# Query maxima of the full layer handed on in two halves, with weights loaded in pieces and biases added by TensorE

## The diff under test

Full units only: the maxima of query tiles 0 to 3 are split, transposed and written as soon as they are there, as MS and MT of half 0, and those of tiles 4 to 7 as half 1. The exponential steps are ordered by half instead of by key tile: first all eight key tiles for queries 0 to 511, then all eight for 512 to 1023. An AV group takes one step, of both heads. The EXP acts of half 0 may begin LEAD after the middle of the unit, those of half 1 LEAD after its end. The spread of the last block unit's EXP acts is gone.

Beside that: the zeros are written in the LOAD steps of units 18 to 23. The weights come per expert in pieces of 256 KB, w1 of experts 0 to 5 behind LOAD of units 26 to 31, w2 behind MT of half 1 of units 25 to 30, experts 6 and 7 after the last EXP act. b2 is loaded at the start as one row, POOL takes the output bias off and splits it in three bfloat16 parts (5 operations), and PE adds it as a product of three rows behind each `down`. DVE makes 10 of the 23 copies of w1. YT has 12 buffers instead of 8.

```diff
-NHT, NYB, NYT = 4, 3, 8
+NHT, NYB, NYT = 4, 3, 12
+STAGED = 13
@@ full_layer
-    L.exp_steps = [dict(n=512, mms=[(ALL, 0, (kt * P, P), (a * P, 4, 2 * P, P))])
-                   for kt in range(TT) for a in range(2)]
-    L.exp_acts = [(2 * kt, 2 * kt + 1) for kt in range(TT)]
-    L.av_groups = [dict(last=2 * kt + 1, late=half, mms=[(h, a, 2 * kt + a, (half * 256, 256), "full", kt, half * 256)
+    L.exp_steps = [dict(n=512, mms=[(ALL, 0, (kt * P, P), (a * 512, 1, 0, 512))]) for a in range(2) for kt in range(TT)]
+    L.exp_acts = [(2 * j, 2 * j + 1) for j in range(TT)]
+    L.av_groups = [dict(last=a * TT + kt, late=kt % 2, mms=[(h, odd, a * TT + kt, (odd * P, 256), "full", kt, a * 256)
@@ plan
-        acts += [(max_at[v + 1] + 0.6, 2, "MS", li, u, 0), (max_at[v + 1] + 2.2, 2, "MT", li, u, 0)]
-        first = min(j for j, at in enumerate(beats) if at >= max_at[v + 1] + LEAD - 0.5)
+        half = (max_at[v] + max_at[v + 1]) / 2 if li else max_at[v + 1]
+        for a, at in enumerate((half, max_at[v + 1])[:1 + li]):
+            acts += [(at + 0.6, 2, "MS", li, u, a), (at + 2.2, 2, "MT", li, u, a)]
+        first = min(j for j, at in enumerate(beats) if at >= half + LEAD - 0.5)
...
+            if li and j == TT // 2:
+                first = min(j for j, at in enumerate(beats) if at >= max_at[v + 1] + LEAD - 0.5)
+                i = max(i, first + first % 2)
             for h in (1, 0):
                 acts.append((beats[i], 4, "EXP", li, u, (j, h)))
-                i += 3 if v == UNITS - 1 and h and j in (1, 3) else 1
+                i += 1
@@ sync
+            sp.dma_start(B2R[:], b2.rearrange("e n -> (e n)").unsqueeze(0)).then_inc(s_b2r, 16)
...
-                    if v in (5, 7, 8, 9, 10, 11):
+                    if v >= 2 * UNITS - 6:
+                        load_expert(v - (2 * UNITS - 6), True)
+                    if 2 <= v - UNITS < 2 + len(CHUNKS):
                         ... zeros ...
                 if kind == "MT":
...
+                    if 2 * UNITS - 7 <= v < 2 * UNITS - 1 and k == 1:
+                        load_expert(v - (2 * UNITS - 7), False)
+                if kind == "B2" and k == 5:
+                    sp.wait_ge(s_b2, 5)
+                    for i in range(3):
+                        sp.dma_start(B2S[i:i + 1, :], B2P[i][:]).then_inc(s_b2s, 16)
-            sp.dma_start(WA[:, :, 0:F], w1.rearrange("e h f -> h e f")).then_inc(s_we, 16)
...
             wait_filled(sp, ("EXP", 1, UNITS - 1, LAST_EXP[1]))
+            for e in range(6, E):
+                load_expert(e, True)
+                load_expert(e, False)
@@ scalar
-            for n in range(SLOTS):
+            for n in range(STAGED):
                 e = act.value_load(EJ[0:1, n:n + 1], min_val=0, max_val=E - 1)
                 nc.scalar.copy(W1S[n].unsqueeze(1), WA[:, bass.ds(e, 1), 0:F]).then_inc(s_wc, 1)
@@ vector
+            for n in range(STAGED, SLOTS):
+                e = dve.value_load(EJ[0:1, n:n + 1], min_val=0, max_val=E - 1)
+                nc.vector.tensor_copy(W1S[n].unsqueeze(1), WA[:, bass.ds(e, 1), 0:F]).then_inc(s_wc1, 1)
             for g0, g1 in NORM_GROUPS:
                 for n in range(g0, g1):
-                    e = dve.value_load(EJ[0:1, n:n + 1], min_val=0, max_val=E - 1)
-                    nc.vector.tensor_tensor(yt.unsqueeze(1), YB[n % NYB].unsqueeze(1), WA[:, bass.ds(e, 1), B2_AT:WEXP],
-                                            ALU.add).then_inc(s_ye, 1)
+                    nc.vector.tensor_tensor(yt, YB[n % NYB], RSB[:, n, 0:HS], ALU.add).then_inc(s_ye, 1)
-                    link(nc.vector.tensor_tensor(yt, yt, RSB[:, n, 0:HS], ALU.add))
@@ tensor, down
+                pe.matmul(YB[n % NYB], ONESB[0:3, :], B2S[:].rearrange("r (e n) -> r e n", e=E)[:, bass.ds(e, 1), :],
+                          start=False, stop=True).then_inc(s_y, 1)
```

More of the change, by code:

```diff
@@ L85, in full_layer @@
                   for t in range(TT)]
[L86 to L91 removed]
+    L.exp_steps = [dict(n=512, mms=[(ALL, 0, (kt * P, P), (a * 512, 1, 0, 512))]) for a in range(2) for kt in range(TT)]
+    L.exp_acts = [(2 * j, 2 * j + 1) for j in range(TT)]
+    L.av_groups = [dict(last=a * TT + kt, late=kt % 2, mms=[(h, odd, a * TT + kt, (odd * P, 256), "full", kt, a * 256)
+                                                            for odd in range(2) for h in range(2)])
+                   for a in range(2) for kt in range(TT)]
     L.kinds = ["full"]
@@ L274, in plan @@
     acts += between(ROUTE_STEPS, 2, 0, max_at[2 * UNITS] + 1.5)
-    acts += [(max_at[2 * UNITS] + 9, 9, "B2F", 2, 0, 0)]
+    acts += [(max_at[UNITS + 2] + 10 + 4 * i, 9, "B2", 2, 0, i) for i in range(6)]
     acts += between(POST_STEPS, 2, 1, exp_end[2 * UNITS - 1] + 100, 1)
@@ L341, in build @@
         FB8 = sb("FB8", [P, E])
+        B2R = sb("B2R", [1, E * HS])
+        B2P = [sb(f"B2P{i}", [1, E * HS], BF16) for i in range(3)]
+        B2S = sb("B2S", [3, E * HS], BF16)
         B1C = sb("B1C", [P, E * FC])
@@ L350, in build @@
         NRM = [sb(f"NRM{i}", [P, 2, TT]) for i in range(2)]
-        MS = [sb(f"MS{i}", [P, 2, 3, TT], BF16) for i in range(2)]
+        MS = [sb(f"MS{i}", [P, 6 * TT], BF16) for i in range(2)]
         MT = [sb(f"MT{i}", [6 * TT, P], BF16) for i in range(2)]
@@ L541, in _, with load_expert @@
             sp.dma_start(B1R[:], b1.rearrange("e (c f) -> (e c) f", f=P)).then_inc(s_small, 16)
+            sp.dma_start(B2R[:], b2.rearrange("e n -> (e n)").unsqueeze(0)).then_inc(s_b2r, 16)
+            def load_expert(e, first):
+                if first:
+                    sp.dma_start(WA[:, e, 0:F], w1[e]).then_inc(s_we, 16)
+                else:
+                    sp.dma_start(WA[:, e, W2_AT:WEXP].rearrange("p (c n) -> p c n", c=FC),
+                                 w2[e].rearrange("(c f) n -> f c n", c=FC)).then_inc(s_we, 16)
             def do(kind, li, u, k):
@@ L830, in do @@
                     wait_filled(act, (kind, li, u, k))
-                    wait(act, s_mrow[v % 2], 32 * (v // 2))
-                    nc.scalar.copy(MT[v % 2][:], ps[:].bitcast(BF16)[0:6 * TT, 0:P]).then_inc(s_aread, 1)
+                    (i, used), n = rows_of(v, k), 6 * TT // (1 + li)
+                    wait(act, s_mrow[i], 32 * used)
+                    nc.scalar.copy(MT[i][0:n, :], ps[:].bitcast(BF16)[0:n, 0:P]).then_inc(s_aread, 1)
                 if kind == "SCALE" and (li, u) == (2, 1):
@@ L854, in sorted_columns @@
                                      bias=GC2[:, 1:2], scale=GC2[:, 0:1]).then_inc(s_xte, 1)
-            act.wait_ge(s_we, 16 * (2 + FC))
+            act.wait_ge(s_we, 16 * 2 * E)
             act.wait_ge(s_ej, 1)
@@ L1061, in do @@
                     if k == (0, 0):
-                        wait(dve, s_split, 4 * (v - 1))
+                        wait(dve, s_split, before(NSP, max(v - 1, 0)))
                     n, tiles = st["n"], st["tiles"]
@@ L1285, in scores @@
                     xv = UNITS * xli + xu
-                    if (j, xh) == (0, 1):
-                        pe.wait_ge(s_mrow[xv % 2], 32 * (xv // 2 + 1))
+                    if xh == 1 and j in (0, TT // 2)[:1 + xli]:
+                        i, used = rows_of(xv, 2 * j // TT)
+                        pe.wait_ge(s_mrow[i], 32 * (used + 1))
                     xms = [(e, i, mm) for e in LAYERS[xli].exp_acts[j]
```

95 lines of the change are left out of this document (61 added, 34 removed).

## The computation

```python
x = hidden_states                       # (2, 1024, 128) f32
x = layernorm(x + sparse_attention(x))  # 16 heads of 8, blocks of 64: first and last block attend to all,
                                        # the others to first, last and three neighbouring blocks
# then one transformer layer, full attention (16 heads of 8) and a top-1 mixture of experts
hn = layernorm(x) * g1 + b1_
x2 = x + softmax(q k^T / sqrt(8)) v @ wo + bo
hn2 = layernorm(x2) * g2 + b2_
idx = argmax(hn2 @ gate_w + gate_b)     # 8 experts
moe = relu(hn2 @ w1[idx] + b1[idx]) @ w2[idx] + b2[idx]     # w1 (8,128,512), w2 (8,512,128)
out = layernorm(x + (x2 + moe))
```

## Where the time went without the edit

| what | us |
|---|---|
| three runs | 721.25, 717.55, 724.67; median 721.25 |
| profiled execution, its own time | 721.08 |
| profiled execution, span | 719.3 |
| PE busy, DVE busy, ACT busy, POOL busy | 596.0, 525.2, 474.2, 215.3 |

### Profiler output for the unedited kernel

One profiled execution on the slowest core, in us unless ns is written; L12 is line 12 of the kernel. 1 busy time (PEld: TensorE's weight loads), 2 busy tenths in 40 slices (PEclk: granted clock), 3 DMA queues, 4 the chain that ended last, 5 costly groups with the idle time before them and its releaser, 6 DMA issues.

```text
span 719.3 us, 21053 instructions
## 1 busy us (share of the span) xinstructions
PE 596.0 (83%) x8509; PEld 278.7 (39%) x8509; DVE 525.2 (73%) x844; ACT 474.2 (66%) x959; POOL 215.3 (30%) x449
## 2 busy tenths in 40 slices
PE   4389879887998899889999999999999988129870
PEld 2245656555565543222232222322222222129760
DVE  3565767767577597998889999999999810805665
ACT  3025556664766337889979999779999964286530
POOL 9223531116576200151243132060000041322233
PEclk9556999999999588999999999999999986659995
DMA  3231334442131201111101121111111090061000
GB/s 96 32 46 20 48 51 65 100 85 38 27 41 28 28 8 18 24 24 25 14 11 24 24 25 24 23 14 20 25 20 21 2 301 22 15 176 50 17 24 10
DMA packets 27505, 29.99 MB, mean 42 GB/s; under 512 B 5209, under 2 KB 22526, under 8 KB 27409
## 3 DMA queue, kind: packets, MB, share of 16 engines
q1 hardware_dynamic: 25904, 25.49, 20.4%
q0 software_dynamic: 1504, 3.16, 1.3%
HBM read 9.48 MB, written 6.64 MB: 22 GB/s over the span
## 4 chain that ended last, share of the span: by engine, by line
PE 59%; DVE 20%; issue 10%; ACT 3%; DMA 3%; POOL 2%; DVEq 1%; SPq 1%; ACTq 1%; another core or an unknown queue 0%; POOLq 0%
PE PO L1255 23%; PE RB L1294 20%; DVE NM L1067 11%; PE EX L1302 5%; PE EX L1189 2%; DMA QKT<-QS 2%; PE RB L1332 2%; PE EX L1341 2%; ACT PR L827 1%; PE EX L1175 1%; PE RB L1195 1%; DVE ST L982 1%; PE RB L1269 1%; DVEq L1108 1%; DVE PR L1129 1%
## 5 line engine op out<-in xcount | busy, mean ns | idle before, releaser
L1067 DVE TENSOR_REDUCE NM<-RB 128x1 f32<-128x1024 f32 (+2 forms) x416 | 422.9, 1063 | 91.1 <-PE RB L1294 80.4
L827 ACT ACTIVATE PR<-EX 128x512 f32<-128x512 f32 x736 | 390.6, 583 | 122.4 <-PE EX L1302 114.7
L1294 PE MATMUL RB<-QKT 48*64 48x128 bf16 (+4 forms) x1600 | 242.7, 318 | 32.8 <-DVE NM L1067 18.4
L1255 PE MATMUL PO<-PR,VB 128*32 128x128 f32 (+1 forms) x4160 | 257.8, 340 | 7.2 <-issue 6.4
L1302 PE MATMUL EX<-QKT 51*64 51x128 bf16 (+4 forms) x2048 | 244.0, 277 | 9.2 <-issue 4.0
L1255 PEld LDWEIGHTS PO<-PR,VB 128*32 128x32 f32 x4160 | 95.5, 112 | 129.2 <-ACT PR L827 75.0
L1294 PEld LDWEIGHTS RB<-QKT 48*64 48x64 bf16 (+1 forms) x1600 | 71.5, 109 | 169.8 <-DVE NM L1067 86.7
L1302 PEld LDWEIGHTS EX<-QKT 51*64 51x64 bf16 (+1 forms) x2048 | 84.6, 109 | 37.4 <-ACT PR L827 26.8
L743 POOL COPY VB<-VST 128x128 f32<-128x128 f32 (+1 forms) x64 | 18.5, 290 | 160.3 <-PE PO L1255 154.5
L753 POOL CAST MS<-NM 128x16 bf16<-128x16 f32 x32 | 6.3, 197 | 199.5 <-DVE NM L1067 160.3
L769 POOL DMA_INDIRECT out_dram<-PR,IDS x23 | 22.6, 984 | 57.3 <-DVE PR L1129 52.4
(11 more groups left out here) (192 smaller groups left out, 437.8 us busy)
## 6 DMA issues: line engine op xcount, KB each, us to landing
QKT<-QS SPq DMA_DIRECT2D x64, 192.0 KB
sorted_rows<-ZERO SPq DMA_DIRECT2D x5, 514.0 KB, 10.0
QS<-in_L_ffn_w_dram SPq DMA_DIRECT2D x1, 2048.0 KB
QS<-in_L_ffn_w_dram SPq DMA_DIRECT2D x4, 512.0 KB
QKT<-sorted_rows SPq DMA_DIRECT2D x5, 256.0 KB, 6.0
QS<-sorted_rows SPq DMA_DIRECT2D x2, 516.0 KB, 6.4
QKT<-MT SPq DMA_DIRECT2D x64, 6.0 KB
X<-_attn_hidden_states_dram SPq DMA_DIRECT2D x2, 384.0 KB, 3.8
```

What stands on the lines that cost most here:

```text
L827: nc.scalar.activation(PR[:, at % RING, h, 0:n], bank(key)[:, 0:n], ACT.Exp).then_inc(s_aread, 1)
L1067: nc.vector.tensor_reduce(NM[v % 2][:, h, tiles[0]:tiles[-1] + 1], ps, AX_X, ALU.max, negate=True).then_inc(s_dread, 1)
L1255: ins = pe.matmul(PO[r:r + 32, o:o + cn], VB[v % 2][:, L.kinds.index(kd), t, h, :], PR[:, (before(NX, v) + e) % RING, h, c0:c0 + cn], star ...
L1294: ins = pe.matmul(spread(ps[r0:r1, c:c + of[1] * of[3]], of), columns(v, h, 0, ROWS6, (l0, 1, 0, ln)), columns(v, h, 1, ROWS6, of), start= ...
```

## Expected

Limits: DVE in full units, PE close behind; EXP acts slowed by weight loads and half clock at their end; clock at their start; DVE in experts. -14.4 - 3 + 2.5 + 0 + 0 - 13.6 = -28.5: 693 us, range 684 to 707.

## On the chip

New time over old: 0.9719, so faster.

The changed kernel takes 700.55 us (median of 4 runs, 697.01 to 707.3) against 722.96 for the kernel before (4 runs, 717.55 to 724.99): ratio 0.9719, 95% interval 0.9663 to 0.9774. Forecast 693, range 684 to 707. The profiled execution took 702.64, its span 700.9. The profiled executions of three kernels further down, "loads at the end", "copies on ACT" and "spread, 128 rows", were slow ones, 1.6 to 1.9% above the fastest of the same kernel.

A forecast was written before the change was run, and what follows sets the result against it.

The forecast's parts named there:

- End of the full layer: Behind the last maximum: 18 EXP acts instead of 22, at 1.10 us with the clock at 1.00; -14.4 us.
- clock at the end: Rival, end of full layer: without the maxima's scores PE drops to 1.2 GHz though nothing stalls it; +8 us, chance 0.12.
- Start of the full layer: First 20 maxima of the full units: no empty beats, clock holds, 1.19 us each; -3 us, ends -5 and 0.
- MS and MT twice: Full units: 16 more MT, 0.17 us of PE each, most hidden; +2.5 us taken, ends 0 and +7.
- Zeros, weight pieces, b2 on POOL: Moved transfers beside the full units and POOL's five operations find room; 0 us, ends -3 and +3.
- Staging: Before the experts: fewer W1 copies on ACT gain 1.1 us, scatters meeting DVE's copies eat it; 0, ends -1.1 and +2.8.
- Experts: Expert slots: DVE loses most of its idle, PE becomes the limit at 1.89 us a slot; -13.6 us, ends -15 and -7.
- DVE stays the limit: Rival, experts: DVE's idle per slot stays, so PE does not become the limit; 700 us, chance 0.10.

The follow-up runs named there:

- loads at the end: Changed kernel with all the weights' pieces issued in one go behind SP's last act, as in the kernel before: 701.62 us, ratio 0.975 to the kernel before.
- copies on ACT: Changed kernel with all 23 copies of W1 on ACT and none on DVE: 706.94 us, ratio 0.975 to the kernel before.
- spread, 128 rows: Changed kernel with b2's product over 128 rows and the first sequence's scatters spread out, five beside the last acts: 693.06 us, ratio 0.958 to the kernel before.
- whole units: Changed kernel with the full units' maxima handed on whole again, one MS and MT per unit, all else kept: 721.06 us, ratio 0.989 to the kernel before.

## Review

### Why the prediction was right, and where it was not

The direction and the range held; the gain was 8 to 10 us smaller than forecast. That the time fell in the range is in part luck: end and experts gave 13 us less than forecast, and the start 4 more.

*End of the full layer* (-14.4, measured -9.5). The count of 18 acts and 1.10 each were right, and so was the arithmetic: with the stall gone the stretch is 21.7 to 22.2, against 22.9 forecast (570.9 to 593.8). The step that failed is the cause. I read the DMA share of 1.14 at 584 beside PE's wait for ACT and blamed the loads. The same stretch held eight scatters, and the kernel before with only these moved shows that the loads alone cost nothing; "whole units" shows that the scatters alone cost all of it. So the rival "clock at the end" came out in size (5 us instead of 8), though not as told: the clock fell behind a stall. The gain that did come is four acts fewer (4 x 1.10 = 4.4), PE's idle times shorter by 0.6 (3.5 to 2.9), and the half clock, which held 17.1 us before (589.4 to 606.5) and 6.8 after (587.4 to 594.2): at 1.98 an act instead of 1.10 that is 4.6, an estimate. The profiled execution is also a lucky one: five kernels with this part unchanged have 29.2 to 30.1, a gain of 7 to 8.

*Start of the full layer* (-3, measured -7.3). The mechanism was right, the size too low: the clock held, and DVE made 1.155 a maximum, not 1.19. One execution (44.1 with halves) hints that this gain is not there every time.

*MS and MT twice* (+2.5): +2.6. 31 maxima in 35.7 us instead of 35.3.

*Zeros, weight pieces, b2 on POOL* (0): +2.0 in one execution; the first full maximum lies at 236.1 to 243.6 in the eleven kernels made from the changed one, and at 239.1 in the kernel before with late scatters, whose start is that of the kernel before. That covers it, and nothing can be told. The prediction put PE's idle times in the block units down to the supply of instructions; the profile only says issue, and no row shows the supply to be the cause.

*Staging* (0): -0.4. The two parts were both there, scatters +0.8 and the rest -1.2. The copies' effect on a scatter was 0.12 to 0.23. The prediction's estimate of 2.5 from the Trainium skill (SBUF — State Buffer, section "SBUF: two separate sides") does not carry over: no scatter beside one of these copies, 0.43 us long, took more than 1.19.

*Experts* (-13.6, measured -5.7). The mis-sized term is the extra product: 0.1 forecast, 0.35 measured, because it keeps the loads of weights beside it from running ahead. 0.25 x 23 = 5.8 us. PE's slot of 1.89 came out at 1.90 once the product had 128 rows. The other 2 to 3 us are left even without the product (64.0 against 61.8), and the sum has no term for them: slot 19's Y was to be taken up 0.1 behind its product, and DVE came 2.6 us behind it, in the microseconds of four outputs. 61.8 + 5.8 + 2.6 is 70.2, against 69.7 measured. In the kernel without the product PE waits 2.8 us for ACT, whose relus are late behind outputs in the same way. No run spaced the outputs, so that they are the cause is read from rows and not shown. DVE's terms were right or a little high (0.87 for 0.95; 18 us from slot 19's addition to the end, forecast 18.2). The rival "DVE stays the limit" is out. A slip without effect: PE alone would have been done near 689 by the prediction's own terms (4.2 + 39.3 + 1.7 from 643.85), not near 692.

### What to carry to other kernels

A stall beside a busy DMA share is not yet a stall by that traffic: list everything that is issued in the same microseconds, and move one thing at a time. Eight indirect DMAs issued back to back held up PE and ACT here, from about 4 to 5.5 us behind the first. Spread out to one every 2.2 us they did not. Runs of four with a pause left PE alone, but DVE and ACT went on late behind them too. A product over few rows among full ones costs its neighbours more than itself; padding it with zero rows was worth 4.5 us of the experts' stretch. And where a stall costs the clock too, it costs twice, so what is late next has to be asked of stalls as well as of engines.

### What was not expected of the hardware

- Eight indirect scatters of 128 rows at 1.27 us: idle of PE and ACT; PE's first ends 5.75 to 5.79 us behind the start of the first scatter in eight traces; 2.9 to 4.9 us of PE's time in all, put down to issue or to one another. The loads at a DMA share of 0.91 to 1.20 gave none. What the scatters hold up is not shown. The Trainium skill (Runtime: NRT & Kernel Launch, section "Instruction fetch mechanics") says that engines fetch their instructions by DMA of their own and that this is mostly hidden. Late fetches would fit idle times on "issue", but the trace gives them little support: between 577 and 590 the instruction queues of the changed kernel carry two packets, at 577.53 and from 586.87 to 587.96, while PE's idle times end at 582.98, 585.21 and 588.13.
- Runs of four outputs at 1.29 us: DVE's next addition comes 5.9 to 6.0 us behind the first output at slots 7, 11 and 19, and 1.6, 2.5 and 2.6 us after PE has its product.
- What an extra product costs a slot, among float32 products of 128 rows: 0.35 us with 3 rows in bfloat16, 0.61 with one row in float32, 0.11 with 128 rows in bfloat16.
- A VectorE copy of 128x512 float32 inside SBUF takes 0.43 us, 0.74 with its register load; it adds 0.12 to 0.23 to a scatter of 0.96.
